# The first layer's norms on ScalarE (scale and bias per row) instead of VectorE

### What is the reference?

```python
def _layernorm(x, axis=-1, eps=1e-05):
    m = jnp.mean(x, axis=axis, keepdims=True)
    v = jnp.var(x, axis=axis, keepdims=True)
    return (x - m) / jnp.sqrt(v + eps)
...
x = x + _layernorm(_L0_attn_ref(_layernorm(x), ...))   # 32 heads of 16, one shared k and v, ALiBi, causal
x = x + _layernorm(_L0_ffn_ref(_layernorm(x), ...))    # one 512x512 product, with 16 low-rank adapters
x = x + _layernorm(_L1_attn_ref(_layernorm(x), ...))   # 32 heads of 128, 8 k/v heads, rope, causal
x = x + _layernorm(_L1_ffn_ref(_layernorm(x), ...))    # SwiGLU, 1376 wide
```

### Which lines change?

The mean and the inverse root `r` of a row are no longer used as (x - mean) * r on VectorE. GpSimd forms -mean * r with one more instruction behind the power, and ScalarE computes r * x + (-mean * r). This holds for the norms that are applied inside the loop of layer 0, 22 of 32; the first two batches' ln1 (4 tiles) and the last batch's ln2 to ln4 (6 tiles) still use `apply` on VectorE. The extra GpSimd instruction is issued for all 32. In ScalarE's step the applications come last, behind that step's exponentials and high halves.

```diff
+        self.shift = sb(f"{name}_shift", [P, BT], F32)
...
         if n >= BT:
-            dve.wait_ge(self.rstd_ready, n - 1)
+            dve.wait_ge(self.rstd_ready, 2 * n - 2)
...
         pool.tensor_tensor(self.rstd[:, t:t + 1], self.var_eps[:, t:t + 1], minus_half[:, 0:1], ALU.pow)\
             .then_inc(self.rstd_ready, 1)
+        pool.wait_ge(self.rstd_ready, 2 * n + 1)
+        pool.tensor_scalar(self.shift[:, t:t + 1], self.mv[:, t, 0:1], self.rstd[:, t:t + 1], -1.0, ALU.mult, ALU.mult)\
+            .then_inc(self.rstd_ready, 1)
+
+    def apply_act(self, act, n, source, target):
+
+        t = n % BT
+        act.wait_ge(self.rstd_ready, 2 * n + 2)
+        act.activation(target, source, ACT.Identity, bias=self.shift[:, t:t + 1], scale=self.rstd[:, t:t + 1])\
+           .then_inc(self.normed, 1)
 
     def apply(self, dve, n, source, target):
 
         t = n % BT
-        dve.wait_ge(self.rstd_ready, n + 1)
+        dve.wait_ge(self.rstd_ready, 2 * n + 2)
...
+    def act_a1(act, b, t):
+        act.wait_ge(xT_done, (b - 1) * BT + t + 1)
+        ln1.apply_act(act, b * BT + t, xrow(b, t), x_tok[:, t, :])
+
+    def act_a2(act, b, t):
+        ln2.apply_act(act, b * BT + t, y[:, t, :], y[:, t, :])
+
+    def act_a3(act, b, t):
+        if b:
+            act.wait_ge(x1T_done, (b - 1) * BT + t + 1)
+        ln3.apply_act(act, b * BT + t, xrow(b, t), x1_tok[:, t, :])
+
+    def act_a4(act, b, t):
+        ln4.apply_act(act, b * BT + t, y[:, t, :], y[:, t, :])
...
             act_prob_hi(act, p)
+        if finishing(b - 2) and s == 1:
+            act_a3(act, b - 2, 1)
+        if finishing(b - 2) and s in (5, 9):
+            act_a4(act, b - 2, (s - 5) // 4)
+        if within(b + 2) and s in (10, 11):
+            act_a1(act, b + 2, s - 10)
+        if finishing(b - 1) and s in (13, 15):
+            act_a2(act, b - 1, (s - 13) // 2)
+        if finishing(b - 1) and s == 15:
+            act_a3(act, b - 1, 0)
...
             norm.moments(dve, n)
-        if finishing(b - 2) and s == 1:
-            dve_a3(dve, b - 2, 1)
-        if finishing(b - 2) and s in (5, 9):
-            dve_a4(dve, b - 2, (s - 5) // 4)
-        if within(b + 2) and s in (10, 11):
-            dve_a1(dve, b + 2, s - 10)
-        if finishing(b - 1) and s in (13, 15):
-            dve_a2(dve, b - 1, (s - 13) // 2)
         if finishing(b - 1) and s == 14:
             dve_n3(dve, b - 1, 0)
             ln3.moments(dve, (b - 1) * BT)
-        if finishing(b - 1) and s == 15:
-            dve_a3(dve, b - 1, 0)
```

### What does the profiler show before the change?

The page is one execution under the profiler, slowest core; times in us unless marked ns, Lnnn a source line. Parts: engine busy times, 40 slices in busy tenths (PEclk is TensorE's granted clock), DMA queues, the critical chain, the costliest instruction groups (busy, mean ns, idle before and its releaser), DMA issues.

```text
span 1228.2 us, 22809 instructions
## 1 busy us (share of the span) xinstructions
PE 1087.4 (89%) x7400; PEld 940.7 (77%) x7400; DVE 773.4 (63%) x2293; ACT 602.8 (49%) x1441; POOL 615.9 (50%) x688
## 2 busy tenths in 40 slices
PE   3677787676779999999999999999999977999995
PEld 3455565455668998999898989999999966888884
DVE  3789778776676566566656565665566776334446
ACT  3466465453455666666565656665665541111110
POOL 1588667663454463445345444544463533544544
PEclk9799898878889999999999999999999988999998
DMA  7121102002100110111001001101000010111101
GB/s 250 57 69 44 51 17 73 17 1 99 53 35 1 53 35 2 52 34 51 0 34 51 32 2 51 34 1 50 34 0 1 9 45 26 52 52 51 51 1 69
DMA packets 36919, 50.37 MB, mean 41 GB/s; under 512 B 4835, under 2 KB 26225, under 8 KB 35827
## 3 DMA queue, kind: packets, MB, share of 16 engines
q1 hardware_dynamic: 36240, 49.27, 11.9%
q10 hardware_dynamic: 614, 0.29, 0.1%
HBM read 44.10 MB, written 5.24 MB: 40 GB/s over the span
## 4 chain that ended last, share of the span: by engine, by line
PE 60%; DVE 8%; ACT 4%; issue 3%; POOL 1%; DVEq 0%; ACTq 0%; POOLq 0%
PE bank L166 19%; PE bank L167 19%; PE bank L168 19%; PE bank L1429 2%; ACT prob L1598 1%; DVE q_sum L1699 1%; DVE q_sum L1694 1%; ACT q_rot L1565 1%; ACT q_rot L1564 1%; DVE pT_lo L1730 1%; DVE turn_tok L1217 1%; DVE post_six L1199 1%; DVE XT_lo L1287 1%; DVE acc L1217 0%; POOL prob L1875 0%
## 5 line engine op out<-in xcount | busy, mean ns | idle before, releaser
L166 PE MATMUL bank<-XT_hi,w_hi 128*128 128x256 f32 x768 | 221.3, 288 | 4.4 <-DVE XT_lo L1287 4.4
L167 PE MATMUL bank<-XT_lo,w_hi 128*128 128x256 f32 x768 | 218.1, 284 | 0.0
L168 PE MATMUL bank<-XT_hi,w_lo 128*128 128x256 f32 x768 | 217.9, 284 | 0.0
L166 PEld LDWEIGHTS bank<-XT_hi,w_hi 128*128 128x128 f32 x768 | 146.7, 191 | 4.6 <-DVE XT_lo L1287 4.6
L168 PEld LDWEIGHTS bank<-XT_hi,w_lo 128*128 128x128 f32 x768 | 146.5, 191 | 0.0
L167 PEld LDWEIGHTS bank<-XT_lo,w_hi 128*128 128x128 f32 x768 | 146.5, 191 | 0.0
L1598 ACT ACTIVATE prob<-prob,neg_max 128x128 f32<-128x128 f32 (+1 forms) x256 | 113.3, 445 | 67.2 <-DVE neg_max L1718 67.2
L1875 POOL TENSOR_SCALAR prob<-prob,row_inv 128x128 f32<-128x128 f32 (+1 forms) x256 | 137.9, 556 | 4.5 <-DVE row_inv L1726 4.5
L1867 POOL TENSOR_TENSOR q_rot<-q_rot,sin 128x512 f32<-128x512 f32 x64 | 82.3, 1286 | 86.0 <-ACT q_rot L1565 86.0
L414 POOL TENSOR_TENSOR prob_lo<-prob,prob_hi 128x768 f16<-128x768 f32 x64 | 105.1, 1644 | 28.4 <-ACT prob_hi L565 28.4
L1863 POOL TENSOR_TENSOR k_rot<-k_rot,sin 128x256 f32<-128x256 f32 x32 | 23.6, 738 | 176.0 <-ACT k_rot L1565 176.0
(11 more groups left out here) (192 smaller groups left out, 3249.7 us busy)
## 6 DMA issues: line engine op xcount, KB each, us to landing
wo_raw<-in_wo_dram SPq DMA_DIRECT2D x9, 1024.0 KB, 4.8
ffn_raw<-in_ffn_w_dram SPq DMA_DIRECT2D x11, 768.0 KB, 4.3
w_raw<-in_w_dram SPq DMA_DIRECT2D x8, 1024.0 KB, 6.3
q_aug<-q_bounce SPq DMA_DIRECT2D x112, 64.0 KB, 2.4
w_raw<-in_w_dram SPq DMA_DIRECT2D x8, 512.0 KB, 4.4
q_bounce<-q_stage SPq DMA_DIRECT2D x16, 192.0 KB, 1.9
X<-in_x_dram SPq DMA_DIRECT2D x4, 512.0 KB, 9.1
out_dram<-X SPq DMA_DIRECT2D x8, 256.0 KB, 2.0
```

What stands on the lines that cost most here:

```text
L166: pe.matmul(out, lh, rh, start=first, stop=False)
L167: pe.matmul(out, lh, rl, start=False, stop=False)
L168: return pe.matmul(out, ll, rh, start=False, stop=last)
```

### What were the times without the change?

| | |
|---|---|
| median of 3 runs | 1234.76 us (1229.36 to 1237.43) |
| the profiled execution's own time | 1229.99 us |
| span in the profile | 1228.2 us, 22809 instructions |
| busy over the span | PE 1087.4 us (89%), DVE 773.4 (63%), POOL 615.9 (50%), ACT 602.8 (49%) |

### Did it help?

Faster: a run takes 2.6% less time than it did.

| | before | after |
|---|---|---|
| median of 4 runs | 1233.26 us (1229.36 to 1237.43) | 1199.57 us (1197.71 to 1199.91) |
| profiled execution, span | 1229.99 us, 1228.2 us | 1199.91 us, 1198.1 us |

The ratio is 0.9739, with a 95% interval from 0.9711 to 0.9768: 2.6% faster.

What follows compares the result with a forecast made beforehand. No engine full in layer 0's loop; a ring of engines, VectorE busiest, bounds it. 18 to 22 us gained less 2 to 4 us of costs, net 18 us: 1,216 us, range 1,200 to 1,231 us.

Steps and rivals of the forecast that it cites:

- The waiting inside the instruction: Layer 0's loop, VectorE's 22 moved norm applications: of about 36.7 us, 12 us work, 25 us waiting for GpSimd.
- The share that lies on the path: Layer 0's loop: about half of VectorE's 36.7 us counted as path, so 18 to 22 us gained.
- the busiest of the ring: Layer 0's loop: engines pass work round, none full; VectorE busiest mostly, 66.6 of 80 us between 50 and 130 us.
- A flat half: About half of the 36.7 us on VectorE in the loop taken as path, work and waiting alike.
- The costs: GpSimd's second small instruction, 12 us in the loop; 2 to 4 us lost to later exponentials and GpSimd's batch-end chain.
- ScalarE's application: Norm application on ScalarE in the loop: some 0.6 us each, 13 us in all, against 72 us idle waiting for scores.
- The way to the other side: Loop: ScalarE, in order, waits for GpSimd's bias, 12 us wholly on path: 1,247 us; slower by over 1% 0.09.

### Why the gain came, and why it was larger than forecast

The main cause of the measured 2.6% is that VectorE no longer waits for GpSimd inside the norm's `tensor_scalar`. The instruction takes 0.53 to 0.55 us when GpSimd rests, and up to 4.14 us when it works; each of the 22 that took over 0.6 us ended 0.28 to 0.32 us after a GpSimd instruction did. The 22 that moved held VectorE 37.0 us, of which 22 x 0.54 = 11.9 us is the work and 25.1 us the waiting. Three runs show that it is the waiting: with the norms left on VectorE, in a form that also puts out a sum (its rows are not the finished norm) and took 0.80 us each time whatever GpSimd did, the kernel took 1206.45 us against 1231.13 us; and 22 dummies of the waiting form, put into the changed kernel, brought back 25.5 us, while 22 dummies of a longer form that does not wait brought back 3.6 us.

The Trainium skill, SBUF — State Buffer, section Who interferes with whom, says that VectorE and GpSimd share a pair of SBUF ports that one of them holds for a whole instruction, and that `tensor_scalar` can need it, but not in the form that also writes its accumulator. The runs agree: 0.80 us with the accumulator, 0.53 to 4.14 us without.

Point by point, what the prediction said and what was found:

- The waiting inside the instruction, read off one application that ended 0.3 us after GpSimd: right. It was put at 25 us; the rows give 25.1 us.
- The share that lies on the path: this is the step that failed. The prediction counted about half of VectorE's 36.7 us, 18 to 22 us, because other steps are held by projections or by the row maxima's round trip. The whole change gave 33.7 us (1233.26 - 1199.57). It also called VectorE the busiest of the ring; that counted waiting as work, for of VectorE's 194.4 us between 40 and 291 us 169.3 us are left without it, less than GpSimd's 174.2 and TensorE's 191.0 us. Waiting and work have different prices. The plain dummies cost 3.6 us for 15.1 us of VectorE's time, 0.24 us for each microsecond; the waiting ones cost 25.5 us for 34.3 us, and with the work in them (11.9 us) at the plain price, 22.4 us of waiting cost 22.6 us, about 1 for 1 (with what it costs GpSimd, which was busy 3.7 us longer beside the waiting dummies than beside the others). A flat half fits neither.
- What the prediction did not have: TensorE's clock. Behind a stop of 2.53 us in the trace of before, the granted clock went to 0.51 to 0.56 for nearly 4 us. Over the loop, TensorE took 191.0 us for 1735 matmuls before and 181.0 us for 1732 after, so of the 31 us by which the loop ended earlier 10.0 us are less busy time and 21 us are idle time gone. At the lower clock level it was busy 52.2 us before and 30.5 us after. In the two other runs with long waits, the waiting dummies and the kernel before with GpSimd's extra instruction, TensorE took 191.6 and 189.7 us for 1735 matmuls; in the two without, the accumulator form and the plain dummies, 184.2 and 181.3 us for 1736 and 1732. That the stops lower the clock is read from this pattern and the one timeline; no run set the clock by itself.
- The costs: GpSimd's extra instruction was put at 0.54 us and 12 us in the loop, and the costs on the path at 2 to 4 us. The instruction takes 0.264 us, 22 x 0.264 = 5.8 us, and alone it cost nothing: the kernel before with it took 1224.90 us, 6.2 us less than without it, and its applications waited 6.8 us less for GpSimd. So this term was too large, and its miss pulls the forecast the same way as the share of the path. ScalarE's application was put at 0.6 us and takes 0.80 us, 17.7 us in the loop; its wait for scores fell by half (73.0 to 36.7 us).
- The way to the other side, ScalarE's order held up by GpSimd's bias so that the time rose to 1,247 us, did not come about: ScalarE waited 3.8 us for the bias, and the time fell.

What stays open: the 25.1 us of waiting and 11.9 us of work at these prices come to about 28 us (25.1 + 0.24 x 11.9), below the 31.6 to 33.7 us measured. For the accumulator form, whose work with the reads of the sum is 19.4 us, they give 23.3 us (25.1 - 0.24 x 7.5, the work above 11.9 us), where 24.7 us were measured. The prices come from the changed kernel. Single runs of one kernel lie 2 to 11 us apart, so the rest may be the prices' uncertainty or a gain of its own from ScalarE's timing; no run separates them. Why VectorE gets its turn after one GpSimd instruction in some cases and after two or three in others was not settled either.

### What carries over to other kernels?

Where the maximum of one instruction's duration is several times its minimum in the same shape, take its shortest time as the work and the rest as waiting, and look in the timeline for the engine whose instructions it ends behind. Such waiting also makes the engine look busier than its work is. Price the two apart: here a microsecond of plain work on VectorE, put into the changed kernel, was worth a quarter, and a microsecond of such waiting about a whole one. A likely reason is that the waiting comes in single pieces of up to 3.6 us (4.14 - 0.54), behind which TensorE stood. The cure here was another engine; another form of the instruction took away most of the time too, but the one tried changed the result.

### What did the runs show of the hardware that was not expected?

One VectorE instruction can wait behind several GpSimd instructions that run back to back: 4.14 us behind three (1.64, 0.66 and 1.63 us). The form of the float32 128x512 instruction that also puts out a sum takes 0.80 us instead of 0.53 us alone, and was quicker in this kernel, where each of its 22 took 0.78 to 0.81 us beside GpSimd. An added GpSimd instruction of 0.264 us per norm made the kernel before 0.45% faster (ratio 0.9932 to 0.9979); VectorE waited 6.8 us less in it.
